# Where the routing shares are applied in the expert stage: eight transfers through HBM and a product on the output

**Profiler page.** The page is one execution under the profiler, slowest core; times in us unless marked ns, Lnnn a source line. Parts: engine busy times, 40 slices in busy tenths (PEclk is TensorE's granted clock), DMA queues, the critical chain, the costliest instruction groups (busy, mean ns, idle before and its releaser), DMA issues.

```text
span 315.9 us, 4882 instructions; the slowest of 8 cores (312.8 to 315.9 us)
## 1 busy us (share of the span) xinstructions
PE 240.5 (76%) x1664; PEld 154.8 (49%) x1664; DVE 205.1 (65%) x626; ACT 158.0 (50%) x287; POOL 135.0 (43%) x136
## 2 busy tenths in 40 slices
PE   0457679999594179852866779788779999989994
PEld 0235555644232042841755633232456777767772
DVE  1899967566714730059974866888575568786675
ACT  3257247253233420403477788979433665546561
POOL 5358152642401023012312006767431668997571
PEclk9999979999789558995556758999958999999999
DMA  6999700005107960034000003344300000000000
GB/s 163 297 341 336 268 12 2 2 1 203 62 1 232 295 272 2 2 70 149 1 0 0 3 0 98 106 149 152 102 0 0 0 0 3 1 0 0 2 1 33
DMA packets 7976, 26.55 MB, mean 84 GB/s; under 512 B 976, under 2 KB 3216, under 8 KB 6928
## 3 DMA queue, kind: packets, MB, share of 16 engines
q1 hardware_dynamic: 7952, 26.25, 25.8%
HBM read 25.98 MB, written 0.26 MB: 83 GB/s over the span
## 4 chain that ended last, share of the span: by engine, by line
PE 48%; DVE 29%; ACT 10%; issue 6%; POOL 4%; DMA 2%; DVEq 0%; SPq 0%; ACTq 0%; POOLq 0%
PE pair L1798 12%; PE pair L1809 6%; DVE STATS L913 5%; PE pair L1502 4%; DVE PROB L1258 4%; ACT PROB L854 4%; PE pair L1511 3%; PE pair L1614 3%; PE pair L1733 3%; DVE MV L922 2%; PE pair L1632 2%; POOL RSTD L551 2%; ACT KQS L796 2%; DMA WMOD<-in_wmod 2%; DVE LATE L957 1%
## 5 line engine op out<-in xcount | busy, mean ns | idle before, releaser
L551 POOL TENSOR_TENSOR RSTD<-VAR,HALF 128x4 f32<-128x4 f32 x25 | 26.4, 1056 | 74.1 <-DVE VAR L927 74.1
L651 POOL TENSOR_TENSOR SCRATCH<-PROB,VQ 128x512 f32<-128x512 f32 x32 | 45.5, 1438 | 24.9 <-DVE HPART L1368 16.0
L1798 PE MATMUL pair<-FTPART,WPART 128*128 128x512 f32 x192 | 50.8, 404 | 0.4 <-DVE RL L1314 0.4
L633 POOL TENSOR_TENSOR WPART<-WG,WPART 128x512 fp32r<-128x512 f32 x24 | 31.5, 1338 | 31.3 <-DVE WPART L1281 31.3
L1798 PEld LDWEIGHTS pair<-FTPART,WPART 128*128 128x128 f32 x192 | 37.0, 195 | 9.0 <-issue 1.2
L1361 DVE TENSOR_TENSOR PROB<-pair,PROB 128x512 f32<-128x512 f32 x32 | 22.1, 691 | 20.6 <-PE pair L1798 14.2
L854 ACT ACTIVATE PROB<-pair 128x1024 f32<-128x1024 f32 x34 | 32.3, 1032 | 5.4 <-PE pair L1733 3.5
L878 ACT ACTIVATE PROB<-pair 128x512 f32<-128x512 f32 x32 | 19.1, 598 | 25.4 <-PE pair L1798 24.6
L1368 DVE TENSOR_TENSOR HPART<-SCRATCH,HPART 128x512 fp32r<-128x512 f32 x32 | 30.0, 950 | 0.1
L1809 PE MATMUL pair<-HPART,WPART 128*128 128x512 f32 x96 | 27.7, 403 | 2.2 <-DVE HPART L1368 2.1
L1258 DVE TENSOR_TENSOR PROB<-PROB,MASK 128x128 f32<-128x128 f32 (+1 forms) x34 | 21.3, 650 | 6.3 <-ACT PROB L854 6.2
(11 more groups left out here) (247 smaller groups left out, 454.4 us busy)
## 6 DMA issues: line engine op xcount, KB each, us to landing
W<-in_w SPq DMA_DIRECT2D x4, 2048.0 KB, 24.5
LATE<-in_w SPq DMA_DIRECT2D x4, 2048.0 KB, 12.3
WG<-in_wg SPq DMA_DIRECT2D x8, 256.0 KB, 2.9
WG<-in_wu SPq DMA_DIRECT2D x8, 256.0 KB, 3.4
WG<-in_wd SPq DMA_DIRECT2D x8, 256.0 KB, 4.0
X<-in_x SPq DMA_DIRECT2D x4, 256.0 KB, 8.0
WMOD<-in_wmod SPq DMA_DIRECT2D x2, 384.0 KB, 17.8
SECOND<-in_second SPq DMA_DIRECT2D x1, 656.0 KB, 11.8
```

The costliest lines, as they stand in the source:

```text
L551: rstd = pool.tensor_tensor(RSTD[:, g, :], VAR[:, g, :], HALF[:, :], ALU.pow)
L633: i = pool.tensor_tensor(WPART[1][:, m % RING, k, :], WG[:, m % 2, k, :], WPART[0][:, m % RING, k, :], ALU.subtract)
L651: pool.tensor_tensor(HW[:, n % WEIGHTED, :], HS[:, n % HIDDEN, :], CWB[:, n // FC, :], ALU.mult).then_inc(s_wt, 1)
L1798: i = pe.matmul(BANK[3 * k + n % 3], WPART[w][:, m % RING, k, P * c:P * (c + 1)], FTPART[f][:, :], start=(step == 0), stop=(step == 2))
```

**Timings so far.**

| what | value |
|---|---|
| time, median of 3 runs | 317.71 us (317.51 to 318.04) |
| the profiled execution | 317.61 us |
| its slowest core's span (first to last instruction) | 315.9 us |
| spans of the 8 cores | 312.8 to 315.9 us |
| expert stage on that core, first up matmul to last DVE instruction | 235.04 to 313.25 us |
| busy over the span | PE 76%, DVE 65%, ACT 50%, POOL 43% |

**Reference program.**

```python
def _L1_ffn_ref(x, router_w, w_gate, w_up, w_down):     # D 128, hidden 512, 8 experts, best 2
    logits = xf @ router_w.T
    scores = softmax(logits)
    topk_scores, topk_ids = top_k(scores, 2)
    topk_scores = topk_scores / topk_scores.sum(-1)
    cw = (one_hot(topk_ids, 8) * topk_scores[..., None]).sum(1)      # the routing shares
    for wg, wu, wd, w in (w_gate, w_up, w_down, cw.T):
        h = silu(xf @ wg) * (xf @ wu)
        acc = acc + w[:, None] * (h @ wd)
    return acc
x = x + gb * _L1_ffn_ref(h, ...)
```

**Patch.** The share moves from the hidden features to the output of each expert. `HS` goes straight to the rounding and the subtraction; POOL's 32 products are gone. The four down steps of an expert accumulate in a bank of their own (`out_bank(m)`, two in turn), and DVE then multiplies that bank by the gate and by `CWB[:, m]` (`shared_out`), and adds it to `ACC` (`accumulated`), which starts from the residual. Finding the best experts is spread over the first three steps. `CWT` is now one 8x512 tile, which SP writes to a scratch tensor `shares` in HBM; from there eight transfers, each of one row to 128 partitions, fill CWB, at most two under way. The 8 spreading matmuls, their ACT copies, `SPREAD` (ACT, 129 us) and POOL's clearing of CWT (167.6 us) go. The shifts are 1 step for rounding and subtraction and 2 for down. The last expert's weights are rounded by ACT at n = 13 to 15 instead of by DVE. The end comes in two halves.

```diff
-HI_LAG = 5
-LO_LAG = 6
-DOWN_LAG = 7
-CAUGHT_UP = (12, 18, 30)
+CHUNKS = E1 * FC
+HALVES_LAG = 1
+DOWN_LAG = 2
+CAST_AT = range(13, 16)
+def weighted_at(n):
+    m, c = divmod(n - HALVES_LAG - DOWN_LAG, FC)
+    return m if c == FC - 1 and 0 <= m < E1 - 1 else None
...
+        SHARED_OUT, ACC = SCRATCH[:, 0:GW], SCRATCH[:, GW:2 * GW]
+        def gate_bank(n):
+            return BANK[n % 2]
+        def up_bank(n):
+            return BANK[2 + n % 3]
+        def out_bank(m):
+            return BANK[7 - m % 2]
...
+            sp.wait_ge(s_cwl, 1)
+            sp.dma_start(d["shares"], CWT[:, :]).then_inc(s_cws, 16)
+            sp.wait_ge(s_cws, 16)
+            for m in range(E1):
+                if m >= 2:
+                    sp.wait_ge(s_cwb[m % 2], 16 * (m // 2))
+                sp.dma_start(CWB[:, m, :], d["shares"][m].partition_broadcast(P)).then_inc(s_cwb[m % 2], 16)
+            for h in range(HALVES):
+                cols = slice(GW // 2 * h, GW // 2 * (h + 1))
+                sp.wait_ge(s_done, h + 1)
+                sp.dma_start(out["out"][:, cols], FTO[:, cols]).then_inc(s_out, 16)
...
-                pool.tensor_tensor(HW[:, n % WEIGHTED, :], HS[:, n % HIDDEN, :], CWB[:, n // FC, :], ALU.mult).then_inc(s_wt, 1)
+            for m in range(RING, E1):
+                rest_of_weights(m)
...
+            for n in range(CHUNKS + HALVES_LAG):
+                k = n - HALVES_LAG
+                if k >= 0:
+                    act.wait_ge(s_hs, k + 1)
+                    if k >= HALVED:
+                        act.wait_ge(s_dn, k - HALVED + 1)
+                    act.activation(HPART[0][:, k % HALVED, :], HS[:, k % HIDDEN, :], ACT.Copy).then_inc(s_hhi, 1)
+                if n < CHUNKS:
...
+                    act.activation(SILU[:, n % 2, :], gate_bank(n), ACT.Silu).then_inc(s_sg, 1)
+                if n in CAST_AT:
...
+            for n in range(CHUNKS + HALVES_LAG):
+                m = weighted_at(n)
+                if n >= HALVES_LAG:
+                    second_half(n - HALVES_LAG)
+                if m is not None:
+                    shared_out(m)
+                if n < CHUNKS:
+                    hidden(n)
+                if m is not None:
+                    accumulated(m)
                 if n == 0:
+                    best_places()
+                elif n == 1:
+                    best_shares()
+                elif n == 2:
                     shares_turned()
...
+                if n >= 2:
+                    pe.wait_ge(s_sg, n - 1)
...
-            for n in range(E1 * FC + DOWN_LAG - len(CAUGHT_UP)):
+            for n in range(CHUNKS + DOWN_LAG):
...
+                if n >= DOWN_LAG:
+                    down(n - DOWN_LAG)
```

More of the change, by code:

```diff
@@ L92 @@
 LAST = len(ALL_UNITS)
-HI_LAG = 5
-LO_LAG = 6
-DOWN_LAG = 7
-CAUGHT_UP = (12, 18, 30)
-def following(n, lag, later=0):
-    done = lambda n: max(0, n + 1 - lag + sum(n >= step + later for step in CAUGHT_UP))
-    return range(done(n - 1), done(n))
+CHUNKS = E1 * FC
[5 more added lines that the diff above has]
+    return m if c == FC - 1 and 0 <= m < E1 - 1 else None
 TO_FFN_INPUT = 3
@@ L235, in build @@
             CW = sb1("CW", [P, OWN, E1])
-            CWT = sb1("CWT", [2 * 32, GW], F32R)
-            SPREAD = sb1("SPREAD", [2 * 32, E1, P], F32R)
+            CWT = sb1("CWT", [E1, GW])
             WG = sb1("WG", [P, 2, 3, FF])
@@ L441, in build @@
         s_cwl = sem("s_cwl")
-        s_spr = sem("s_spr")
-        s_cwp = sem("s_cwp")
-        s_cwb = sem("s_cwb")
+        s_cws = sem("s_cws")
+        s_cwb = [sem(f"s_cwb{m}") for m in range(2)]
         s_ft32 = sem("s_ft32")
@@ L782, in _ @@
             act.preload_act_table(ACT.Sqrt)
-            for k in range(2):
-                rows = slice(32 * k, 32 * (k + 1))
-                act.activation(SPREAD[rows, :, :], IDENT[rows, 32 * k:32 * k + E1].unsqueeze(2).to_broadcast([32, E1, P]), ACT.Copy)\
-                    .then_inc(s_spr, 1)
             def all_terms(g, part, s_terms):
@@ new lines, in shared_out, with accumulated @@
+            def shared_out(m):
+                dve.wait_ge(s_dn, FC * (m + 1))
+                dve.wait_ge(s_cwb[m % 2], 16 * (m // 2 + 1))
+                if m:
+                    dve.wait_ge(s_acc, m)
+                dve.scalar_tensor_tensor(out=SHARED_OUT, in0=out_bank(m), scalar=MODC[:, 2:3], in1=CWB[:, m, :], op0=ALU.mult,
+                                         op1=ALU.mult).then_inc(s_wt, 1)
+            def accumulated(m):
+                dve.wait_ge(s_wt, m + 1)
+                if m == 0:
+                    dve.wait_ge(s_xotc, 1)
+                dve.tensor_tensor(ACC, SHARED_OUT, ACC if m else XOT[:, :], ALU.add).then_inc(s_acc, 1)
@@ L1378, in _ @@
+            for h in range(HALVES):
+                cols = slice(GW // 2 * h, GW // 2 * (h + 1))
+                dve.wait_ge(s_wt, E1 + h)
+                dve.tensor_tensor(FTO[:, cols], SHARED_OUT[:, cols], ACC[:, cols], ALU.add).then_inc(s_done, 1)
         @block.tensor
@@ L1805, in down @@
                 pe.wait_ge(s_hlo, n + 1)
-                if n == 0:
-                    pe.wait_ge(s_xotc, 1)
+                if m >= 2 and c == 0:
+                    pe.wait_ge(s_wt, m - 1)
                 for step, (w, f) in enumerate(((0, 0), (0, 1), (1, 0))):
-                    i = pe.matmul(BANK[7], WPART[w][:, m % RING, 2, P * c:P * (c + 1)], HPART[f][:, n % HALVED, :],
-                                  start=(n == 0 and step == 0), stop=(n == E1 * FC - 1 and step == 2))
+                    i = pe.matmul(out_bank(m), WPART[w][:, m % RING, 2, P * c:P * (c + 1)], HPART[f][:, n % HALVED, :],
+                                  start=(c + step == 0), stop=(c == FC - 1 and step == 2))
                 i.then_inc(s_dn, 1)
-            def shares(m):
-                if m:
-                    pe.wait_ge(s_cwb, m)
-                else:
-                    pe.wait_ge(s_spr, 2)
-                    pe.wait_ge(s_cwl, 1)
-                pe.matmul(BANK[6], SPREAD[:, m, :], CWT[:, :], start=True, stop=True).then_inc(s_cwp, 1)
             def turn_shares():
```

101 lines of the change are left out of this document (36 added, 65 removed).

**Predicted.** PE bounds the kernel now; a DVE-ACT cycle replaces it. Product(5) at 248.7 plus 26 x 2.06, 4.7 and 1.1 gives product(31) at 308.1; last down ends 311.2, plus 3.9 makes span 315.1, plus 1.7 makes 316.8 us; range 315.0 to 319.3.

**Outcome.** Faster: a run takes 0.54% less time than it did.

| | before | after |
|---|---|---|
| median of 11 runs each, one job | 317.57 us | 316.3 us |
| lowest and highest | 316.59 to 318.51 | 314.69 to 316.63 |
| ratio, 95% interval | | 0.9946 (0.9931 to 0.9962) |
| profiled execution, and its span | 317.61, 315.9 | 315.73, 314.0 |

In some executions of any kernel the cores of one or both halves of the chip show a lower granted clock and take some per cent longer; medians and ratios in this document are of the executions without that. A second job gave 316.4 (6 runs) against 318.7 (15 runs), ratio 0.9929 (0.9899 to 0.9959). So the change makes the kernel faster by about 0.6%. The forecast was 316.8, or 0.5 more.

The account below looks back on a forecast made before the run.

Parts of the forecast that it names:

- the ring: Expert stage: cycle of DVE product, ACT rounding, DVE subtraction and next product, without slack, 2.06 us a turn (2.03 to 2.08).
- meetings with POOL: From about 272 us, POOL's work on expert 7's weights lengthens two DVE subtractions, adding 1.1 us (0 to 2.9).
- last down step: End of the expert stage: PE's last down step takes 0.99 us at full clock and ends at 311.2 us.
- What becomes the bound: Expert stage: a DVE-ACT cycle of 2.06 us, with `shared_out` adding 4.7 us, replaces PE's 2.04 us step as bound.
- the longer ring: Rival: DVE-ACT cycle takes 2.10 us through more crossing, with POOL collisions at 2.9 us; 319.6 us, chance 0.17.
- The start: Stage from 235.04 us: clock rises at about 239.9, product(0) at 238.0, product(3) at 244.6, product(5) at 248.7, uncertain by 0.5.
- PE waits before down: Expert stage from about 270 us: PE idles before down until the subtraction ends, some 0.7 us an expert.
- `accumulated`, ACT's casts: Expert stage: the sums hide in DVE's 0.8 us wait; three weight-rounding copies on ACT cost nothing, at most 0.1 each.
- The transfers: Shares through HBM: first row lands at 248.6 to 250.2 us, before its need at 250.8; later ones hidden too.
- PE setting the pace: Rival: product, rounding and subtraction overlap enough to hide `shared_out`, PE stays the bound; 310.6 us, chance 0.08.
- Late shares: Rival: reads of one row take twice 3.8 us, first lands at 254.0, all ends 3.2 us later; 320.0 us, chance 0.10.
- What goes: Expert stage: about 5 us of PE's spreading matmuls and POOL's 32 products with their stall and tail, within 12 us.

Follow-up runs that it names:

- experiment 5: Changed kernel without POOL's three subtractions for expert 7's weights: 314.4 us, ratio 0.9873 to the kernel before; product(5) to product(31) 56.5 us, 1.15 less.
- Experiment 2: Changed kernel with DVE's subtraction and PE's down step each one step later: 312.6 us, ratio to before 0.9742; repeated on another chip 311.1 us, ratio 0.9787.
- experiment 1: Changed kernel with `shared_out` behind the product of its step and `accumulated` one step later: 311.5 us (1 run); product(5) to product(31) 54.3 us, 3.4 less.
- experiment 4: Changed kernel with the seven `shared_out` over 256 of 512 columns: 320.0 us, ratio 0.9931 (0.9827 to 1.0036); product(5) to product(31) some 1.75 us less.
- experiment 3: Changed kernel with 22 unread 128x512 sums on DVE behind products without `accumulated`: product(5) to product(31) 58.7 us, 1.05 more; no comparable time.
- Experiment 9: Changed kernel with nine unread matmuls in PE's two gaps before the last down steps: 315.9 us, ratio 0.9937 to the kernel before; tail 6.9 to 7.1 us.
- experiment 6: Changed kernel without the shares' transfers to HBM and back and DVE's waits for them: 316.2 us, ratio 0.9932, against 0.9929 of the changed kernel.
- experiment 7: Changed kernel with SP writing the shares only after expert 0's four down steps: 319.9 us, ratio 1.0046 to the kernel before.
- experiment 10: Changed kernel with subtraction and down step one step later and the last `accumulated` behind the last subtraction: 311.2 us against 318.3 before, ratio 0.978.
- Experiment 8: Kernel before without its eight spreading matmuls, ACT's copies and POOL's wait for them: 315.5 us against 318.7; first to last product 64.7 to 65.8 us.

**Why the prediction was right, and which of its terms were off.**

Faster was the likeliest case (0.52), and 316.3 lies in the range. The terms, against the trace of the kernel after:

| term | forecast | after |
|---|---|---|
| product(5) starts | 248.7 | 248.72 |
| 26 turns of the ring | 53.6 (2.06 each) | 51.9 (1.99 each: 57.64 less the next two) |
| seven `shared_out` | 4.7 | 4.6 (7 x 0.66) |
| meetings with POOL | 1.1 | 1.17, and 1.15 by experiment 5 |
| product(31) to the last down step's start | 2.17 | 2.13 |
| last down step | 0.99 | 1.65 |
| last matmul to the end | 3.9 | 3.86 |
| span, and around it | 315.1, 1.7 | 314.0, 1.7 |

- *What becomes the bound*: right. Experiment 2 takes the ring away by order alone and gains 3.9 us in the 26 steps; experiments 1 and 4 price what stands on it, experiment 3 shows that load on DVE is not the bound.
- *The length of the ring* was mis-sized. I read the crossing from ACT to DVE as 0.10 in the earlier trace rows, chose 0.08 and kept 0.05 as the lower end; it is 0.04. The row that I read it from is of a product, and there PE's matmuls (12 from 238.45 us, 3.68 long) and ACT's Silu end within 0.01 us of each other. The subtraction waits on two semaphores as well, but that of the down steps has long been passed, so only the rounding holds it; two semaphores by themselves, as the rival of the longer ring had it, cost nothing here. That the two ends together made the 0.10 was not tried. With 0.02 less from DVE to ACT it makes 0.06 to 0.07 a turn, and 26 turns make 1.7 us. It decides what the 26 steps gain: by the forecast's terms they would take 59.4 us, 0.8 more than the 58.6 of the kernel before, and all of the gain would lie in the tail; they took 57.6.
- *The last down step* was mis-sized the other way, by 0.66: I took a clock of 1.00, and did not ask what PE's waits before it do to the clock. Experiment 9 fills them, and no core loses its clock there. The two errors together are -1.0, of a difference of the spans of -1.1; that the forecast came so near is in part the luck of their opposite signs.
- *The start* was right to 0.1 us at product(0), product(3) and product(5). The granted clock was 0.66 in 239 to 240 (0.55 before) and 1.00 behind it, so it rose some 0.2 us earlier than the 239.9 of the forecast.
- *PE waits before down* "from about 270, some 0.7 us an expert": the onset was right. The weight load of the down step at 270.78 waits 0.17 us for the subtraction, right behind product(14), and PE's first marked wait is 0.61 us at 275.93, behind the meeting with POOL. After that an expert takes 8.65 us, 0.5 more than four steps of 2.04, which is less than forecast as the ring is shorter.
- *`accumulated`, ACT's casts* at nothing: right, as the timeline above shows for the first. For the casts: behind each of the three ACT still waited for the product, 0.36 us behind the first and the last (270.38 to 271.00).
- *The transfers* are hidden: right. CWT was written to HBM at 243.68 and the first read issued at 245.16, and experiment 6 finds no cost. In experiment 7, 5.6 us pass from the write's issue to the first `shared_out` (249.24 to 254.87). If it was as long in the kernel after, the first share stood there at about 249.3, an estimate, within the forecast's 248.6 to 250.2, and 1.4 us before its need. The forecast's second estimate, 5.0 us (243.8 to 248.8), takes its 2.0 us a transfer from a section of the Trainium skill, "DMA: Bandwidth & Descriptors", "Anatomy of one DMA — SWDGE (gpsimd) path", which is on transfers that GpSimd issues; these are issued by SP, and the 5.6 measured are 0.6 more.
- *POOL against DVE*: right in count and size. The Trainium skill, "SBUF — State Buffer", section "SBUF: two separate sides", has a DVE instruction with two inputs in SBUF and a GpSimd instruction that reads SBUF exclude one another for a whole instruction. The trace agrees: subtractions and sums of 0.69 took from 0.90 to 1.77 under POOL's work, the product with one input in PSUM 0.68.
- *Rivals.* PE setting the pace at 310.6 did not come true; the order of experiment 10 shows nearly that, at 311.2. The longer ring did not. Late shares did not; experiment 7 puts the price at one for one, plus the clock on some cores.
- *What goes* was said to be worth about 12 us of PE time. Experiment 8 finds 3.5 for the spreading matmuls and their waits, where 5 were counted: the forecast took each of the eight matmuls as a full gain, also in the steps in which PE waits for a subtraction.

**What to carry to other kernels.**

When a change shortens the lag between an engine's instructions, write down the cycle that goes from an instruction over the other engines back to the next one of its kind, and add it up from starts, not from busy shares: here DVE was busy 72% of the stage and still set its pace. What is placed on such a cycle is paid in full each time (`shared_out`, a meeting with POOL, a wait for a transfer), what is placed in its waiting time costs nothing as long as it fits (`accumulated`; of 22 added sums all but the two that POOL held). Where the cycle is as long as the bound beside it, one more step of lag for the dependent instruction can be worth more than taking work away: here 3.9 us in 26 steps, against 1.75 for half of `shared_out`.

A crossing between two engines that counts 26 times should be read from a wait with a single releaser, and its error multiplied before it is waved through.

**What the runs showed of the hardware.**

- The granted clock, 0.98 in one microsecond and 0.50 in the next, fell where PE ran three matmuls between waits of 1.54 and 1.03 us. The last three matmuls then took 1.65 us instead of 0.96; they were slow on 22 of the 48 cores of six profiled executions. With nine matmuls without a reader in the waits they took 0.96 to 0.98 on all eight cores, and the tail got no longer, since they filled a wait. With a first wait of 0.32 to 0.38 us and a second of 1.01 to 1.03 (experiment 1) they took 0.96 or 0.97 on all eight cores, too.
- From ACT's end to the start of a DVE instruction that waits for it are 0.04 us, from DVE's to ACT's 0.03. From one DVE instruction to the next that waits for nothing are 0.61 of 0.69 us, as in the earlier trace rows.
- A write of 16 KB to HBM, with the wait for its end, held SP for 1.48 to 1.57 us until the read behind it was issued. A read of one 2 KB row into 128 partitions was usable about 4.1 us after its issue (250.81 to 254.87); that is 0.3 us more than the loads of 256 KB take to land in the earlier trace rows, so that all its 128 parts read the same row cost no more than that.
- Two DVE instructions in a row can both be held by POOL: 1.73 and 1.77 us in experiment 1, 1.68, 1.75 and then 1.17 in experiment 3. With one step of lag to spare (experiment 2) PE's step over that took 2.59 us instead of 2.04 (271.75 to 274.34), so PE lost 0.55.
